# Reordering the last tiles and the tail of a three-layer decoder kernel: earlier chain for the last tile, one mix matmul per four tiles, tanh for the sigmoid

### What does this kernel compute?

```python
# layer 2: autocorrelation attention; per head and channel the 8 best delays, softmax over them
corr = ifft(fft(q) * conj(fft(k))).real
w, idx = top_k(corr, 8);  w = softmax(w)
out = sum_i w_i * v[min(idx_i + pos, L - 1)]
x = layernorm(x + out)
# layer 3: linear layer with a low-rank part, mixed per pair of tokens
H = x @ W.T + b                      # 512 -> 512
z = x @ A                            # 512 -> 32
H_slice = H[:, anchors, :8]          # anchors: every second token
delta_slice = z[:, anchors] @ LiMEs.T
logits = 0.5 * H_slice / max|H_slice| + 0.5 * delta_slice / max|delta_slice|   # maxima over ALL tokens
probs = softmax(logits)
mask = sigmoid((probs - second_largest(probs)) / 0.5)
weights = probs * mask;  weights /= sum(weights) + 1e-9
p_mix = repeat(weights, 2) @ LiMEs
x = layernorm(x + H + 0.5 * (z * p_mix) @ Bmat)
```

### Which lines change?

In iteration NT the last tile's delay picks go ahead of the weight products on DVE, and the weighted sum of tile NT-2 moves from iteration NT to NT+1, behind the transposes of the last tile's weights. In NT+1 on DVE the weight split goes ahead of layer norm 2; on PE the high half of the linear layer goes behind the last weighted sum. In NT+2 the last tile's z is interleaved with its first 8 columns of H. The sigmoid is computed as (tanh + 1) / 2, which drops an addition and a reciprocal. The mix is one matmul per four tiles, on the transposed weights times a block mask (made on DVE, straight from PSUM), instead of 16 matmuls on a masked table made on POOL. The last tile's residual addition and three of the four `mix_low` go from DVE to POOL.

```diff
@@ PE: sums, iterations NT+1 and NT+2
-                def delayed_sum():
-                    pe.wait_ge(spec_ready, m * 2 - 2)
-                    wait(pe, summed2, m - 2)
+                def delayed_sum(back=1):
+                    pe.wait_ge(spec_ready, (m - back) * 2)
+                    wait(pe, summed2, m - back - 1)
...
+                def last_z_and_first8():
+                    pe.wait_ge(x2t_hi, NT)
+                    pe.wait_ge(summed2, NT)
+                    pe.wait_ge(spec_ready, NT * 2)
+                    for k in range(KD):
+                        nc.tensor.matmul(ps_last_z, lhsT=was[0][:, k], rhs=x2t[0][:, k], start=(k == 0), stop=False)
+                        for half in range(2):
+                            nc.tensor.matmul(ps_first8, lhsT=x2t[0][:, k], rhs=wfs[half][:, k, 0:E], start=(k == 0 and half == 0), stop=False)
+                    pe.wait_ge(x2t_lo, NT)
+                    for k in range(KD):
+                        mm = nc.tensor.matmul(ps_last_z, lhsT=was[1][:, k], rhs=x2t[1][:, k], start=False, stop=(k == KD - 1))
+                    mm.then_inc(z_done, 1)
+                    for k in range(KD):
+                        mm = nc.tensor.matmul(ps_first8, lhsT=x2t[1][:, k], rhs=wfs[0][:, k, 0:E], start=False, stop=(k == KD - 1))
+                    mm.then_inc(h8_done, 1)
+
+                if isinstance(m, int) and m == NT + 1:
+                    turn_weights()
+                    delayed_sum(2)
+                    weight_spectra()
+                    ffn_h_low()
+                    turn_x2()
+                    base(2)
+                    delayed_sum()
+                    ffn_z()
+                    ffn_h_high()
+                    ffn_d()
+                    ffn_h_low()
+                    return
+                if isinstance(m, int) and m == NT + 2:
+                    turn_x2()
+                    base(3)
+                    last_z_and_first8()
+                    ffn_d()
+                    return
...
-                if c and b:
+                if c and isinstance(m, int) and m == NT:
+                    base(0)
+                elif c:
                     delayed_sum()
@@ PE: tail
-            pe.wait_ge(tail_step, 22 + NT)
+            pe.wait_ge(tail_step, 20 + NT)
             nc.tensor.transpose(ps_mixt, tail["mixw"][:], ident[:]).then_inc(mix_turned, 1)
...
-                for g in range(j * BATCH, (j + 1) * BATCH):
-                    mm = nc.tensor.matmul(ps_mix[j][:, g % BATCH], lhsT=lime_rows[:, g], rhs=mixt[:, 1:P:2], start=True, stop=True)
-                mm.then_inc(mix_done, 1)
+                pe.wait_ge(mix_spread, j + 1)
+                nc.tensor.matmul(ps_mix[j], lhsT=lime_raw[:], rhs=mix_rows[:, j * BATCH:(j + 1) * BATCH],
+                                 start=True, stop=True).then_inc(mix_done, 1)
@@ DVE: iterations
-                if d:
+                last_weights = isinstance(m, int) and m == NT + 1
+                if d and not last_weights:
                     norm2_stats()
                 if b:
                     delay_peaks()
                 if c:
                     split_weights()
+                if last_weights:
+                    norm2_stats()
...
+                if isinstance(m, int) and m == NT:
+                    delay_picks()
                 if c:
                     weight_product(0)
                     weight_product(1)
...
-                if b:
+                if b and not (isinstance(m, int) and m == NT):
                     delay_picks()
@@ DVE: tail
-            did(nc.vector.tensor_scalar(tail["sig"][:], tail["lexp"][:], 1.0, None, ALU.add))
-            settle()
-            did(nc.vector.reciprocal(tail["over"][:], tail["sig"][:]))
-            settle()
-            did(nc.vector.tensor_tensor(tail["sig"][:], tail["prob"][:], tail["over"][:], ALU.mult))
+            did(nc.vector.scalar_tensor_tensor(tail["sig"][:], tail["lexp"][:], 1.0, tail["prob"][:], ALU.add, ALU.mult))
...
+            def spread_mix(j):
+                dve.wait_ge(mix_turned, 1)
+                nc.vector.tensor_tensor(batch(mix_rows, j), ps_mixt[:, 1:P:2].unsqueeze(1).to_broadcast([P, BATCH, P // 2]),
+                                        batch(blocks, j).unsqueeze(2).to_broadcast([P, BATCH, P // 2]), ALU.mult).then_inc(mix_spread, 1)
...
+            spread_mix(0)
+            spread_mix(1)
             mix_z(0)
+            spread_mix(2)
+            spread_mix(3)
+            mix_low(0)
             mix_z(1)
-            mix_low(0)
             mix_z(2)
             mix_z(3)
-            mix_low(1)
-
-            dve.wait_ge(h_done, NT)
-            nc.vector.tensor_tensor(x1_all[:, NT - 1, E:], ps_h[:, E:], x1_all[:, NT - 1, E:], ALU.add).then_inc(h_last, 1)
-            finish(0)
-            mix_low(2)
-            finish(1)
-            mix_low(3)
-            for j in range(2, NT // BATCH):
+            for j in range(NT // BATCH):
                 finish(j)
@@ ACT: tail
-            nc.scalar.activation(tail["lexp"][:], tail["over"][:], ACT.Exp, scale=-2.0).then_inc(tail_exp, 1)
-            act.wait_ge(mix_turned, 1)
-            nc.scalar.copy(mixt[:], ps_mixt).then_inc(mixt_copied, 1)
+            nc.scalar.activation(tail["lexp"][:], tail["over"][:], ACT.Tanh).then_inc(tail_exp, 1)
+            act.wait_ge(h_done, NT)
+            act.wait_ge(h_kept, 2 * NT - 2)
+            nc.scalar.copy(hraw[:, E:], ps_h[:, E:]).then_inc(h_copied, 1)
@@ POOL: tail
-            nc.gpsimd.tensor_tensor(lime_rows[:], lime_raw[:].unsqueeze(1).to_broadcast([P, NT, P]),
-                                    blocks[:].unsqueeze(2).to_broadcast([P, NT, P]), ALU.mult).then_inc(lime_spread, 1)
+            pool.wait_ge(h_copied, NT)
+            nc.gpsimd.tensor_tensor(x1_all[:, NT - 1, E:], hraw[:, E:], x1_all[:, NT - 1, E:], ALU.add).then_inc(h_kept, 1)
+            pool.wait_ge(h_kept, 2 * NT - 1)
+            def mix_low(j):
+                pool.wait_ge(zp_hi, j + 1)
+                tiles = slice(j * BATCH, (j + 1) * BATCH)
+                low(zps[2 * R:3 * R, tiles], z_all[2 * R:3 * R, tiles], zps[2 * R:3 * R, tiles]).then_inc(zp_lo, 1)
+
+            mix_low(1)
+            mix_low(2)
+            pool.wait_ge(zp_lo, NT // BATCH - 1)
...
+                if k == 1:
+                    pool.wait_ge(tshifted, 2)
+                    mix_low(NT // BATCH - 1)
+                    pool.wait_ge(zp_lo, NT // BATCH)
```

More of the change, by code:

```diff
@@ L198, in build @@
         blocks = sb("blocks", [P, NT])
-        lime_rows = sb("lime_rows", [P, NT, P])
+        mix_rows = sb("mix_rows", [P, NT, P // 2])
         bias = sb("bias", [P, D])
@@ L208, in build @@
         z_all = sb("z_all", [P, NT, P])
-        wfs = [wfs_high, sb("wfsl", [P, KD, D], F32R)]
         magnitudes = sb("magnitudes", [P, 2 * NT, E])
@@ L222, in build @@
         red = sb("red", [P, 6, NT])
-        mixt = sb("mixt", [P, P])
+        wfs = [wfs_high, sb("wfsl", [P, KD, D], F32R)]
         zps = sb("zps", [P, NT, P], F32R)
@@ L230, in build @@
         tshift = sb("tshift", [P, NT, 1])
-        ps_mix = [ps[:, 6 - j % 2, 0:BATCH * P // 2].rearrange("r (g a) -> r g a", g=BATCH) for j in range(NT // BATCH)]
+        ps_mix = [ps[:, 6 + j % 2, 0:BATCH * P // 2].rearrange("r (g a) -> r g a", g=BATCH) for j in range(NT // BATCH)]
         ps_last = [ps[:, g % 8] for g in range(NT)]
@@ L235, in build @@
         ps_first8 = ps[:, 6, 0:E]
+        ps_last_z = ps[:, 5, 0:P]
         const_in, exact_in, dft_in, fft_in, ffn_in, small_in, preset = (
@@ L286, in build @@
         vhat_swapped = [sem("vhat_swapped0"), sem("vhat_swapped1")]
-        lime_spread = sem("lime_spread")
         crossed = sem("crossed")
@@ L323, in build @@
         mix_turned = sem("mix_turned")
-        mixt_copied = sem("mixt_copied")
+        mix_spread = sem("mix_spread")
         mix_done = sem("mix_done")
@@ L698, in base @@
                     pe.wait_ge(ds_kept, NT)
-                elif g < 7:
+                elif g == 5:
+                    pe.wait_ge(mix_spread, NT // BATCH)
+                elif g < 8:
                     pe.wait_ge(zp_ready, NT // BATCH)
-                elif g == 7:
-                    pe.wait_ge(h_last, 3)
                 else:
                     pe.wait_ge(tout_ready, g - 7)
+                if g == NT - 1:
+                    pe.wait_ge(h_last, 2)
+                    pe.wait_ge(h_kept, 2 * NT - 1)
                 nc.tensor.matmul(ps_last[g], lhsT=ident[:], rhs=x1_all[:, g], start=True, stop=False)
@@ L800, in iteration2 @@
                     turn_weights()
-                if c and not b:
-                    base(0)
                 if a:
@@ L809, in iteration2 @@
                 if d:
-                    if not c:
-                        base(3)
                     turn_x2()
@@ L814, in iteration2 @@
                     weight_spectra()
-                    if not b:
-                        base(2)
-                if d and c:
+                if d:
```

(31 more changed lines are left out.)

### What does the profiler show before the change?

The page is one execution under the profiler, slowest core; times in us unless marked ns, Lnnn a source line. Parts: engine busy times, 40 slices in busy tenths (PEclk is TensorE's granted clock), DMA queues, the critical chain, the costliest instruction groups (busy, mean ns, idle before and its releaser), DMA issues.

```text
span 651.8 us, 10622 instructions
## 1 busy us (share of the span) xinstructions
PE 609.9 (94%) x3088; PEld 474.2 (73%) x3088; DVE 497.0 (76%) x1389; ACT 311.5 (48%) x521; POOL 221.8 (34%) x279
## 2 busy tenths in 40 slices
PE   5999899999999999999999986979999999998685
PEld 5878788888888888888888874756667767665552
DVE  5687687687687687687787788688898888986486
ACT  6855553543543544544544445344554545432226
POOL 0561111111111021021021005557686776755414
PEclk9999899999999999999999998989999999999799
DMA  9610001000001001001001008444434343320006
GB/s 360 203 44 2 16 18 33 17 18 33 16 16 32 16 16 32 16 16 32 16 16 33 3 15 242 133 133 124 119 102 123 101 122 105 91 72 0 1 1 258
DMA packets 23666, 44.70 MB, mean 69 GB/s; under 512 B 5232, under 2 KB 6128, under 8 KB 23632
## 3 DMA queue, kind: packets, MB, share of 16 engines
q1 hardware_dynamic: 23632, 44.30, 22.5%
HBM read 23.31 MB, written 4.19 MB: 42 GB/s over the span
## 4 chain that ended last, share of the span: by engine, by line
PE 77%; DVE 10%; ACT 4%; issue 3%; POOL 3%; DMA 2%; SPq 0%; ACTq 0%; DVEq 0%; POOLq 0%
PE ps L427 16%; PE ps L428 16%; PE ps L429 16%; PE ps L793 5%; PE ps L771 5%; PE ps L439 4%; PE ps L736 4%; PE ps L619 3%; PE ps L758 2%; PE ps L560 2%; ACT side L1409 2%; PE ps L745 2%; DVE tstat L1328 2%; PE ps L776 1%; DMA cx<-ctx_in_dram 1%
## 5 line engine op out<-in xcount | busy, mean ns | idle before, releaser
L1409 ACT ACTIVATE side<-mag,search 128x1376 int8<-128x1376 f32 x64 | 92.4, 1444 | 78.6 <-DVE search L908 40.5
L1614 POOL TENSOR_TENSOR stl<-x_all,sth 128x512 fp32r<-128x512 f32 x15 | 20.2, 1346 | 171.0 <-ACT sth L1374 154.4
L427 PE MATMUL ps<-wdh,sth 128*128 128x512 f32 (+1 forms) x176 | 73.3, 416 | 1.1 <-DVE stl L1004 1.1
L428 PE MATMUL ps<-wdl,sth 128*128 128x512 f32 (+1 forms) x176 | 70.6, 401 | 0.0
L429 PE MATMUL ps<-wdh,stl 128*128 128x512 f32 (+1 forms) x176 | 70.2, 399 | 0.0
L427 PE MATMUL ps<-wgh,sth 128*128 128x512 f32 (+1 forms) x180 | 68.2, 379 | 0.0
L427 PE MATMUL ps<-wuh,xsh 128*128 128x512 f32 (+1 forms) x180 | 68.1, 378 | 0.0
L428 PE MATMUL ps<-wgl,sth 128*128 128x512 f32 (+1 forms) x180 | 66.9, 372 | 0.0
L429 PE MATMUL ps<-wuh,xsl 128*128 128x512 f32 (+1 forms) x180 | 66.7, 371 | 0.0
L429 PE MATMUL ps<-wgh,stl 128*128 128x512 f32 (+1 forms) x180 | 66.7, 370 | 0.0
L428 PE MATMUL ps<-wul,xsh 128*128 128x512 f32 (+1 forms) x180 | 66.5, 370 | 0.0
(11 more groups left out here) (214 smaller groups left out, 1499.9 us busy)
## 6 DMA issues: line engine op xcount, KB each, us to landing
vhat<-vhat SPq DMA_DIRECT2D x32, 256.0 KB, 3.7
x_all<-xT_dram SPq DMA_DIRECT2D x16, 256.0 KB, 2.6
x_all<-x_dram SPq DMA_DIRECT2D x16, 256.0 KB, 2.7
cx<-ctx_in_dram SPq DMA_DIRECT2D x16, 256.0 KB, 2.9
khat<-vhat SPq DMA_DIRECT2D x32, 128.0 KB, 2.0
khat<-vhat SPq DMA_DIRECT2D x64, 64.0 KB, 2.0
out_dram<-tout SPq DMA_DIRECT2D x16, 256.0 KB, 2.0
x_all<-w_gateT_dram SPq DMA_DIRECT2D x4, 688.0 KB, 5.9
```

What stands on the lines that cost most here:

```text
L427: nc.tensor.matmul(out_ap, lhsT=a[0], rhs=b[0], start=start, stop=False)
L428: nc.tensor.matmul(out_ap, lhsT=a[0], rhs=b[1], start=False, stop=False)
L1409: nc.scalar.activation(side[:], mag[:, p], ACT.Sign, bias=thr[:], scale=-1.0, accum_out=balance[:]).then_inc(balanced, 1)
L1614: return nc.gpsimd.tensor_tensor(out_ap, raw, hi.bitcast(F32), ALU.subtract)
```

### How long did it take before?

| what | value |
|---|---|
| time, median of 3 (lowest to highest) | 654.64 us (652.49 to 655.18) |
| the profiled execution's own time | 653.66 us |
| its span | 651.8 us |
| PE busy | 609.9 us (94%) |
| DVE busy | 497.0 us (76%) |
| ACT busy | 311.5 us (48%) |
| POOL busy | 221.8 us (34%) |
| chain that ended last | PE 77%, DVE 10%, ACT 4%, issue 3%, POOL 3%, DMA 2% |
| 613.0 to 627.0 us: PE, DVE busy; granted PE clock | 10.10, 9.49 us; 0.69 |
| 627.0 to 651.8 us: PE, DVE busy; granted PE clock | 15.62, 18.32 us; 0.94 |

### What did the forecast say?

One chain in the last 60 us, from tile 15's delay weights to the last statistics, decides. Savings of 2.0, 0.6 and 2.0 us make 4.6 off 654.64, or 650.0, shaded to 650.3 us; range 647.8 to 652.8.

### Did it help?

The edit saved 0.64% of the run time.

The kernel takes 650.13 us with the change (median of 6, 648.18 to 650.89), against 654.37 us before (median of 6, 652.44 to 655.18, measured beside it). The ratio is 0.9936, 95% interval 0.9921 to 0.9951: 4.2 us faster.

What follows compares the result with a forecast made beforehand.

Steps and rivals of the forecast that it cites:

- the turned weights 2.2 us earlier: Tile 15's delay weights: with picks ahead of 2.35 us of weight products on DVE, PE turns them about 2.2 us earlier.
- 0.2 us back between there and the magnitudes: Turned weights to magnitudes: moved PE work loses some, interleaved z regains some; 0.2 us longer, magnitudes near 611.0, 2.0 us earlier.
- tanh for the exponential: Mask ahead of the mix weights' transpose: saves 1.2 us on DVE, about 0.6 us comes through behind two base matmuls.
- from this transpose to the first statistics: Mix transpose to first statistics: DVE loses an addition and a low part, no ACT copy stands between; 1.1 us saved.
- the silent step: Magnitudes at the tail's start: their duration was taken as unchanged, with 0 us forecast up to the next reduction.
- the step by which two more low parts leave DVE: Last eight tiles, after the first statistics: 1.4 us leaves DVE; PE's pace, bases behind ACT, keeps perhaps 0.9 us.
- strongest way to slower: PE pauses before the last weighted sum halve its clock earlier, doubling some 8 us of matmuls: about 658 us; slower 0.05.

### Why was the prediction right in its time and wrong in two of its steps?

The forecast was 650.3 us, from savings of 4.6 us; the kernel took 650.13 us, against 654.37 us before. The main cause is the last tile's chain, on which the whole tail waits. Its delay weights were turned (transposed on TensorE) 2.23 us earlier, counted from the last correlation on TensorE, because its picks no longer stand behind 2.34 us of weight products on VectorE (DVE). And the magnitudes operation at the start of the tail (the absolute values whose maxima scale the logits) takes 0.43 us instead of 1.43, because GpSimd's table multiply is gone. These two are 3.2 us of the 3.9 us between the two traces.

Right: the turned weights 2.2 us earlier (measured 2.23; with the new order of the last iterations alone, 2.26). The forecast then gave 0.2 us back between there and the magnitudes, for matmuls that lose their pause; measured was nothing (18.56 us before, 18.58 after).

Right, as far as the trace of the changed kernel shows: tanh for the exponential saves 1.2 us on DVE, but only about half comes through, since the transpose of the mix weights then stands behind two base matmuls (which put the residual into PSUM) on TensorE (PE). The mix weights are ready at 620.32, PE starts the transpose at 620.99, and the stage from the magnitudes' reduction to this transpose is 0.70 us shorter (0.6 forecast). With the exponential put back into the changed kernel the transpose came 1.19 us later, but 0.6 us of that was a small DVE operation held up by GpSimd; and the kernel took 652.38 us against 653.71, which gives up 3.0 of the 4.2 us. Its trace doesn't show where so much went, so what tanh is worth in the kernel's time isn't shown. The Trainium skill, "ScalarE: Activation LUTs", section "Table sets: the hidden batching unit", puts exp and tanh in one table set; the trace agrees: both activations take 0.31 us, and the tanh starts 0.04 us after its input is done, as the second exponential of the kernel before does.

Right: from this transpose to the first statistics of the last layer norm 0.94 us less (1.1 forecast), where an addition and a low part (the low half of a float32r pair) no longer stand on DVE.

Missed, the silent step that the magnitudes, 1.43 us in the kernel before, keep their duration: the sum put nothing for them. 1.0 us of it was waiting: GpSimd's 3.61 us multiply, off the chain, ran until 1.15 us behind their start. With the multiply put back into the changed kernel, its result read by nobody, the magnitudes took 2.69 us and the last outputs came 2.53 us later. With the new iteration order alone, and so the multiply still there, only 0.98 us of a 2.24 us earlier start was left (652.78 us against 653.85). This term was worth 1.0 us to the change as a whole, and it decided how much of the earlier chain paid.

Missed, the step by which two more low parts leave DVE, worth 1.4 us, of which 0.9 us comes through because PE paces the last tiles: the stretch from the first statistics to the last pair of outputs took 16.63 us instead of 16.19, 0.44 us more. It was named rightly that PE would pace it, but not that PE would be slower. With four mix matmuls in place of 16, PE was busy for 1.22 of 3 us; the granted clock was then at half for 3 us, and the first 4 products and the bases for 3 tiles took 2.03 and 3.65 us instead of 1.18 and 2.84. With two matmuls of zeros put into the pauses the granted clock stayed full, the bases took 2.74 us, and the kernel took 647.8 us against 653.85 (ratio 0.9914, 0.989 to 0.9937). In the two traces of the new tail in which the clock stayed full, this one and the one with the exponential put back, the stretch took 15.68 us, against 16.63 with the change and 16.19 before: so the clock cost 0.95 us, and without that loss the step would have brought 0.5 us and not 0.9. The forecast had this clock risk in its strongest way to slower, but placed it ahead of the last weighted sum, where the clock stayed at 1.00. That the thin mix causes the fall is likely but not proven: with the exponential put back, PE was busy for the same 1.22 of 3 us and the clock did not fall in the profiled execution. What decides between the two outcomes is open.

Not forecast and left open: from the last pair of outputs to the end there are 4.94 us after and 4.46 before. All runs with the new tail show 4.8 to 5.0 us, and the one with the new order of the iterations alone shows 4.47.

So the closeness of the total is luck: errors nearly cancel. Against the forecast of 4.6 us the two traces differ by 3.93 us. They have 1.0 us more in the magnitudes and 0.2 us more ahead of them, but 1.34 us less (0.9 expected, 0.44 lost) from the first statistics to the last outputs and 0.48 us less behind them.

### What carries over to other kernels?

A row's duration holds waits as well as work: before a sum moves an operation, see what the neighbour on GpSimd did while it ran, and compare it with the same operation elsewhere. An operation off the chain can still cost most of its length if it holds up one on the chain (2.5 us for a multiply of 3.6 us here), so it is better placed where VectorE reads from PSUM or waits. A change that takes matmuls away from TensorE should be judged with the granted clock of the stretch behind it: here fewer matmuls were followed by slower ones, and adding two matmuls of zeros went with a faster kernel.

### What did the runs show of the hardware?

The magnitudes operation on VectorE, with two operands in SBUF, ended 0.27 to 0.28 us behind GpSimd's multiply whenever that was already running: it took 1.43, 2.68 and 2.69 us in three kernels, 0.43 us alone. An addition of 128 x 8 elements that reads PSUM took 0.17 us both under the multiply (at 612.33 in the kernel before) and with GpSimd idle. The other way round, a GpSimd operation on 128 x 2 elements, 0.19 us alone, took 0.69 us when it started just behind a VectorE operation. Timeline of the kernel before:

```profile
634.51 0.68 DVE L1320 TENSOR_TENSOR zps<-z_all,zps 32x512 fp32r<-32x512 f32 x1
634.56 0.69 POOL L1735 TENSOR_TENSOR trstd<-tmv,presets 128x2 f32<-128x2 f32 x1 [0.37 <-DVE tneg L1333]
```

In these rows the one that started first delayed the other. The Trainium skill, "SBUF — State Buffer", section "Who interferes with whom", says that a VectorE instruction with two inputs in SBUF and a GpSimd instruction that reads SBUF lock each other out for the whole instruction; these traces agree. It also lists `tensor_scalar` among those that can take the shared ports: here one on 128 x 16 elements took 1.14 and 0.78 us under GpSimd's addition, 0.17 us otherwise, and ended 0.02 to 0.03 us behind it. In the changed kernel that addition starts at 620.12, 0.09 us behind the start of the last operation of the chain (620.03 to 620.32), and costs nothing, by a margin of a tenth of a microsecond in their starts.

In the changed kernel TensorE's granted clock fell to 0.50 with no pause longer than about 1.0 us in the 3 us before; it was only thinly busy, for 1.22 us. With the exponential put back into that kernel it was as thinly busy and the clock stayed at 1.00. Executions of one kernel differ too: with the exponential, mean clocks of 0.970 to 0.983 went with times of 655.5 to 650.0 us.

Between profiled executions the last correlation, ahead of everything that was changed, started anywhere from 578.18 to 583.29 us. Terms of about 1 us are therefore read from a common point inside the trace and not from the spans.
